# A graph network kernel: another order of transposes and products among the build items of its last stage

### What does this kernel compute?

```python
h = features @ kernel
msgs = edge_vals[:, None] * h[edge_col]
out = jax.ops.segment_sum(msgs, edge_row, num_segments=features.shape[0])
return jax.nn.relu(out + bias)
...
x = _layernorm(x + _L1_gnn_ref(x, L1_gnn_kernel, L1_gnn_bias, edge_weight, src, dst), axis=-1)
```

### What does the change do?

The list has 15 builds and 21 pieces of work (14 transposes of a bankful, 7 products) in a full column. Before, the work stands in one block per group, between its second and its third build. After, some work follows every build, in even shares by number. Each group has the same pieces as before, so the additions of VectorE keep their places.

```diff
--- before.py
+++ after.py
@@ -459,7 +459,7 @@
             work, items, n = behind_items(2), [], 0
             for m, b in enumerate(builds):
                 items.append(b)
-                upto = n if m % 3 != 1 else (m + 2) * len(work) // len(builds)
+                upto = (m + 1) * len(work) // len(builds)
                 items += work[n:upto]
                 n = upto
             return items
```

### What does the profiler show before the change?

One profiled execution on the slowest core, in us unless ns is written; L12 is line 12 of the kernel. 1 busy time (PEld: TensorE's weight loads), 2 busy tenths in 40 slices (PEclk: granted clock), 3 DMA queues, 4 the chain that ended last, 5 costly groups with the idle time before them and its releaser, 6 DMA issues.

```text
span 873.5 us, 21212 instructions
## 1 busy us (share of the span) xinstructions
PE 723.7 (83%) x8649; PEld 620.0 (71%) x8649; DVE 753.5 (86%) x1139; ACT 553.3 (63%) x985; POOL 84.7 (10%) x83
## 2 busy tenths in 40 slices
PE   2564988778686799999889984899999999999993
PEld 2443977778686799899788883777776777777761
DVE  3797999899999877767897889889999999999846
ACT  1268667868667577776968763575555655555545
POOL 1683000000100000000110012000000000000003
PEclk9775899899999799999999996899999999999996
DMA  7710000000000020000000000000000000000003
GB/s 189 149 28 16 1 2 2 2 2 2 1 2 2 1 60 2 15 1 2 1 1 2 1 1 1 2 2 2 2 2 0 0 0 0 0 0 2 2 1 76
DMA packets 15709, 12.54 MB, mean 14 GB/s; under 512 B 2968, under 2 KB 14369, under 8 KB 15508
## 3 DMA queue, kind: packets, MB, share of 16 engines
q1 hardware_dynamic: 11645, 8.45, 4.1%
q0 software_dynamic: 2080, 1.69, 0.9%
q10 hardware_dynamic: 1908, 1.32, 0.6%
HBM read 9.03 MB, written 2.40 MB: 13 GB/s over the span
## 4 chain that ended last, share of the span: by engine, by line
PE 42%; DVE 38%; ACT 8%; issue 6%; DMA 3%; POOL 2%; DVEq 0%; SPq 0%; ACTq 0%
DVE hot L1171 16%; PE ps L778 14%; PE ps L642 11%; DVE score_bufs L1188 10%; PE ps L758 7%; PE ps L767 6%; DVE nb L1331 2%; ACT score_bufs L942 2%; PE ps L621 1%; DVE stats L1235 1%; POOL rstd L554 1%; ACT xs L954 1%; DMA score_bufs<-edge_numbers,bidx 1%; DMA edge_numbers<-arena 1%; DVE xa L1342 1%
## 5 line engine op out<-in xcount | busy, mean ns | idle before, releaser
L642 PE MATMUL ps<-nb,score_bufs 125*125 125x129 f32 x2500 | 318.2, 282 | 65.1 <-DVE score_bufs L1188 63.7
L642 PEld LDWEIGHTS ps<-nb,score_bufs 125*125 125x125 f32 x2500 | 295.4, 192 | 82.2 <-DVE score_bufs L1188 69.5
L1171 DVE TENSOR_TENSOR hot<-edge_pairs,iota 128x3200 f16<-128x3200 bf16 (+1 forms) x252 | 319.1, 1310 | 20.2 <-PE ps L621 13.0
L942 ACT ACTIVATE score_bufs<-ab,nb 125x625 f32<-125x625 f32 x250 | 197.9, 819 | 47.8 <-PE ps L642 47.0
L1188 DVE TENSOR_TENSOR score_bufs<-score_bufs,arena 125x625 f32<-125x625 f32 x250 | 193.9, 802 | 37.2 <-ACT score_bufs L942 36.4
L778 PE MATMUL ps<-arena,hcur 125*128 125x500 f32 (+1 forms) x350 | 146.4, 544 | 0.2 <-ACT arena L1021 0.2
L1021 ACT COPY arena<-ps 125x500 f32<-125x500 f32 (+1 forms) x175 | 86.2, 536 | 82.7 <-PE ps L767 82.1
L928 ACT CAST arena<-ps 125x450 uint8<-125x450 f32 x189 | 84.5, 526 | 64.8 <-PE ps L621 64.8
L1013 ACT ACTIVATE arena<-ps 125x450 f32<-125x450 f32 x189 | 90.1, 528 | 54.2 <-PE ps L758 53.8
L758 PEld LDWEIGHTS ps<-nb,hot 128*128 128x128 f16 x3150 | 94.8, 97 | 27.4 <-issue 17.0
L758 PE MATMUL ps<-nb,hot 128*128 128x50 f16 x3150 | 97.9, 186 | 17.4 <-DVE nb L1331 11.2
(11 more groups left out here) (130 smaller groups left out, 390.3 us busy)
## 6 DMA issues: line engine op xcount, KB each, us to landing
so<-in_x_dram SPq DMA_DIRECT2D x1, 1400.0 KB
xs<-in_x_dram SPq DMA_DIRECT2D x1, 1400.0 KB
out_dram<-so SPq DMA_DIRECT2D x6, 224.0 KB
hot<-in_x_dram SPq DMA_DIRECT2D x1, 1120.0 KB
arena<-in_dst_dram SPq DMA_DIRECT2D x2, 350.0 KB
arena<-in_src_dram SPq DMA_DIRECT2D x1, 350.0 KB
arena<-in_edge_weight_dram SPq DMA_DIRECT2D x1, 350.0 KB
edge_numbers<-arena ACTq DMA_DIRECT2D x1, 350.0 KB
```

What stands on the lines that cost most here:

```text
L642: last = pe.matmul(ps[0:P, SUM_BANK[c] + k // 3, (k % 3) * (D + 1):(k % 3 + 1) * (D + 1)], SC[n % RING][:, k * P:(k + 1) * P], nbl[:, r, 0 ...
L942: nc.scalar.activation(SC[n % RING], ab[:, j * JC:(j + 1) * JC], ACT.Sigmoid, bias=NB[l][:, r, B:B + 1]).then_inc(B_s, 1)
L1171: return nc.vector.tensor_tensor(to.rearrange("q w (v u) -> q w v u", u=2), at.rearrange("q (w u) -> q w u", u=2).unsqueeze(2).to_broadcas ...
```

### How long did it take before?

| what | before |
|---|---|
| time, median of three | 875.0 us (874.47 to 876.56) |
| the profiled execution's own time | 875.3 us |
| its span | 873.5 us |
| TensorE matmul busy | 723.7 us (83%) |
| VectorE busy | 753.5 us (86%) |
| ScalarE busy | 553.3 us (63%) |
| GpSimd busy | 84.7 us (10%) |
| the chain that ended last | PE 42%, DVE 38%, ACT 8%, issue 6% |
| mean granted clock of TensorE | 0.94 of full |

### What was expected?

The prediction took TensorE and VectorE, both nearly full and waiting for each other twice a column, as the bound. 1.2 us a column over ten columns gave 12 us, less 1 us back: 886 us, range 878 to 893 us.

### Faster or slower?

The edit cost 1.2% of the run time.

The kernel after takes 884.7 us (883.0 to 888.8) against 874.7 us (the median of four executions, the three of the table above among them): a ratio of 1.0123, 95% interval 1.0098 to 1.0149, so it is slower, by 1.2%. Its profiled execution has a span of 882.6 us against 873.5 us; the mean granted clock is the same (0.939 and 0.94).

What follows compares the result with a forecast made beforehand.

Steps and rivals of the forecast that it cites:

- no work is saved: In the last stage, with TensorE and VectorE nearly full, the change removes no work; only a wait can go or come.
- The size of the two moves: In groups of P1 and P6, the third build now precedes the product: 2 x 0.41 = 0.82 us a column.
- P1's delay: P1 now comes after its group's third build of 0.41 us; VectorE already waits 1.11 us for it a column.
- The cost of more changes between builds and fp32 work: On TensorE, ten more changes a column at 0.09 us, about half in stretches it bounds: 0.4 us.
- The sum of a column: Later products and more changes on TensorE together lengthen each column by 1.2 us.
- The number of columns: Ten columns have VectorE's additions and pay the loss, 12 us in all.
- What comes back at the end: Smoother use of the two transpose banks and a sooner start of the tail give back 1 us.
- The rival: Even spread ends products before VectorE asks; the 1.11 us wait goes in ten columns: 864 us; chance of faster 0.12.

### Why was the prediction right?

**That the time goes up, and why.** The forecast was that no work is saved, that in a full column two products (P1, the second, and P6, the last) now stand behind the third build of their group where they stood ahead of it, and that VectorE waits for just these two before it can make the next one-hots. That is the main cause of the measured outcome, and it is shown. With only these two moves made in the kernel before, and no work spread, a column took 0.87 us more, where the whole change costs 1.14 us; the time was 884.7 us against 875.8, a ratio of 1.0118 (1.0081 to 1.0154), where the whole change has 1.0123 (1.0098 to 1.0149). With the change made and only these two moves put back, a column took 0.28 us more and the ratio was 1.0038 (1.0015 to 1.0061). TensorE and VectorE close a ring: P6, its addition, one-hots, builds, P1, its addition, one-hots, builds, P6. Whatever stands in the ring ahead of a product that is waited for makes every column longer, as long as nothing in the ring has slack.

**The size of the two moves.** Forecast were 0.82 us a column, 0.41 for each build. Measured were 0.49 us with P1's move made alone and 0.38 us with that of P5 and P6 made alone, 0.87 us together and additive. P1's addition waited 1.60 us for 1.11, so the whole delay was passed on.

**What the forecast took without reading it.** That P1's delay counts in full needs more than VectorE's wait for P1: it needs the one-hots behind it to be late for TensorE. The prediction showed such a wait of TensorE only behind P6. Behind P1 there was none in the kernel before; the one-hots of group 3 were ready just as TensorE arrived (they end at 716.80 us, the builds start at 716.93 us, and 0.13 us lie between the two where TensorE does wait). With slack there, P1's half of the forecast would have shrunk by it; that there was none was good luck for the forecast. At P6 too the two engines stood nearly level: VectorE waited about 0.06 us for it before.

**The cost of more changes between builds and fp32 work.** Forecast were 0.4 us a column, from 0.09 us a change and five changes in the stretches that TensorE bounds. The rest of the spreading costs 0.28 us a column with the two products early (24.57 - 24.29) and 0.27 us with them late (25.43 - 25.16). In one stretch it can be read what costs: from the builds of group 3 to those of group 4 TensorE is never idle in either kernel, builds and product take the same, and the transposes take 1.56 us for 1.39, because three blocks of them stand behind builds where one did. That is 0.17 us for two changes, 0.09 each. The other 0.1 us is not split further.

**The sum of a column.** Forecast 1.2 us, measured 1.15 us.

**The number of columns was off by one.** The prediction took ten; nine lose 1.15 us or a little more each, 10.4 us together. Column 2 takes 24.03 us for 23.93: its group 0 has no additions on VectorE, so its next one-hots don't stand behind P6; that this is the reason is read from the code and was not tested. Columns 1 and 2 together lose another 0.3 us. So the columns cost 10.8 us, where the prediction had 12.

**What comes back at the end was of the right kind.** The prediction took 1 us back for the two transpose banks and a sooner start of the tail. In the tail of before TensorE waited 0.35 us at the transposes and 0.60 us for the copy of the last build; after, that build stands ahead of the last products, and both waits are gone. The tail gives back 0.65 us net. So 10.1 us are left of the forecast 11, in the medians 10.0 us; the two slips, 1.2 us too much for the columns and 0.35 us too much taken back, are of opposite sign.

**The way to a faster kernel did not open.** The rival was that an even spread lets each product end before VectorE asks for it. What counts is not evenness but the place of the two products that are asked for: both came later. The wait for P1 went from 1.11 to 1.78 us instead of to nothing.

**What else the trace after puts forward, and is not the cause.** ScalarE waits 1.8 us more a column, for P6. With its copy moved out of the way, so that this wait vanished, the kernel was still at a ratio of 1.0099 (1.0069 to 1.0129), with 25.45 us a column. That wait fell beside TensorE's longer one for the one-hots.

### What carries over to other kernels?

Where two in-order engines feed each other, find the few results that one of them really waits for, and put the other's independent work behind them, not ahead; a share-by-count spread moves such a result without anyone meaning to. The price can be read before the change: the time of each piece that comes ahead of the result, once per round, less any slack on the way. So read two things, how long the engine waits for the result, and whether what it makes next is late for the other engine; here both paths stood level within 0.1 us. The lever is short the other way: with one more build put behind each of the two products a column was 0.14 us shorter in the trace instead of 0.41 (ratio of the times 0.998, 0.9956 to 1.0004, which takes in no change), since VectorE had waited only about 0.06 us for P6.

### What did the runs show of the hardware?

Mixing short kinds of matmul costs little but not nothing. In the chain four fp32 transposes take 0.52 us right behind fp16 builds and 0.43 us otherwise, though each is shown as 280 to 290 ns long (the ends are modelled): they overlap, and the stretch in the chain, not the mean of one, is what they cost. The Trainium skill, TensorE: Matmul & The Clock Gate, section Step-by-step: what each phase is for, says that the drain of one matmul overlaps the fill of the next; the 0.43 us for four of 280 ns agree. It follows for reading a page that TensorE's busy time may rise with nothing more to do: the transposes of the whole kernel went from 89.0 to 102.7 us busy and the builds of this stage from 97.9 to 113.1 us, at the same counts (625 and 3150), because a group cut into pieces shows its ends more often: 50 builds in one piece take 1.44 us, and in pieces of 18, 16 and 16 they take 0.63 + 0.57 + 0.57 us. That is 29 us, of which TensorE's total shows 8.4 us (732.1 for 723.7), as pieces that overlap are not added up there.

Also unlooked for: in the kernel before with both products made late (and with P5 and P6 alone), TensorE's builds of group 1 waited last for ScalarE, 0.8 us, and in the kernel after for VectorE, 1.2 us, with the start of the group about 4.5 us behind P6 in both. In the former the one-hots were done at 711.81 us and the builds started at 711.94. That is the 0.13 us that lie between one-hots and builds elsewhere, so VectorE alone would have held them as long: the two paths behind P6 ended together. Who is named as the last to be waited for is then a matter of hundredths; that shortening ScalarE's path alone would give nothing there was not tried.
